# Relative position bias by way of a table in HBM, read back through overlapping rows

## The edit

The bias units are dropped. In their place the table of all distances (16 heads by 320 distances, three bf16 parts) is made by three matmuls after slot s2, written backwards by ScalarE, saved to a scratch tensor in HBM, and read back as the six bias tiles through overlapping rows. The keys of a tile come in turned order that way, so the matmuls with the identity use a turned identity. The rests of the key chunks move into other buffers, and with them the memset of c_in; some units of the values change slots; some semaphores are merged.

```diff
 SLOTS, its last two lines:
-         "b5": "t", "b6": "kbv", "c0": "v", "c1": "b", "c2": "v", "c3": "v", "c4": "v", "c5": "bbv", "c6": "v", "c7": "vvvv",
-         "d0": "v", "d1": "vvv", "m0": "vv", "m1": "vv", "m2": "vv", "m3": "vv", "m4": "v", "m5": "v"}
+         "b5": "t", "b6": "kv", "c0": "v", "c1": "v", "c2": "v", "c3": "v", "c4": "v", "c5": "vv", "c6": "v", "c7": "vvvv",
+         "d0": "v", "d1": "vvv", "m0": "vv", "m1": "vv", "m2": "vv", "m3": "v", "m4": "v", "m5": ""}
...
+        rel_rows = nc.dram_tensor("rel_rows", (3 * H, REL_N), BF16, kind="Internal").ap()      # REL_N = 320
...
 SyncE, behind the loads of f1 and f2, ahead of the key saves:
+            sp.wait_ge(ready("rel_rev"), 3)
+            for part in range(3):
+                sp.dma_start(rel_rows[part * H:part * H + H, :], rel[32 * part:32 * part + H, :]).then_inc(ready("rel_saved"), 16)
+            sp.wait_ge(ready("rel_saved"), 48)
+            for part in range(3):
+                for t in range(2):
+                    row = rel_rows[part * H:part * H + 1, 129 - 128 * t:130 - 128 * t]
+                    skewed = bass.AP(row.tensor, row.offset, [[1, 128], [REL_N, H], [1, T]])
+                    sp.dma_start(BT[:, part, t, :].rearrange("p (h q) -> p h q", h=H), skewed).then_inc(ready("bias_in"), 16)
...
         def rest(i):
-            kind, _, w = SPLIT_COLS[i]
-            return rk[:, i % 4, 0:w] if kind else r1[:, i % 2, 0:w]
+            at_col = (4736, 5248, 3600, 4112)[i % 4]
+            return scratch[:, at_col:at_col + CHUNKS[i][1]]
...
 GpSimd:
+            gp.memset(c_pg, 0.0).then_inc(ready("c_zeros"), 1)
             low_parts(0, len(SLOT_UNITS["s0"] + SLOT_UNITS["s1"] + SLOT_UNITS["s2"]))
...
-            gp.memset(c_in, 0.0).then_inc(ready("c_zeros"), 1)
-            gp.memset(c_pg, 0.0).then_inc(ready("c_zeros"), 1)
...
-            low_parts(early, len(SPLIT_COLS))
+            low_parts(early, len(CHUNKS))
+            gp.wait_ge(ready("part_low"), len(CHUNKS))
+            gp.memset(c_in, 0.0).then_inc(ready("c_zeros"), 1)
...
 TensorE, in the slots:
-                    if kind == "b":
-                        by_query = PS[:, bank, :].rearrange("p (h q) -> p q h", h=H)
-                        pe.wait_ge(ready("rb_stacked"), 3)
-                        for q in range(32 * n, 32 * n + 32):
-                            a = 128 * (q // T) - q % T + T - 1
-                            mm = pe.matmul(by_query[:, q % 32, :], bc("onehot", 96)[:, a:a + 128],
-                                           rbs[:, :], start=True, stop=True)
-                        mm.then_inc(ready("part_ps"), 1)
...
 TensorE, after slot s2:
+            pe.wait_ge(ready("rb_stacked"), 3)
+            for part in range(3):
+                r = slice(32 * part, 32 * part + 32)
+                mm = pe.matmul(PS[32 * part:32 * part + H, 7, 128:128 + REL_N], rbs[r, :], bc("onehot")[r, :], start=True, stop=True)
+            mm.then_inc(ready("rel_ps"), 1)
...
 TensorE, ahead of the first maxima:
-            pe.wait_ge(ready("part_low"), len(SPLIT_COLS))
+            pe.wait_ge(ready("bias_in"), 96)
+            pe.wait_ge(ready("rel_rev"), 4)
...
 ScalarE, after the first three chunks, ahead of the loads of weight, const and row:
+            ac.wait_ge(ready("rel_ps"), 1)
+            for part in range(3):
+                r = slice(32 * part, 32 * part + H)
+                last = PS[r, 7, 128 + REL_N - 1:128 + REL_N]
+                backwards = bass.AP(last.tensor, last.offset, [list(last.ap[0]), [-1, REL_N]])
+                ac.activation(rel[r, :], backwards, ACT.Copy).then_inc(ready("rel_rev"), 1)
+            last = bc("bident")[:, 127:128]
+            ac.wait_ge(ready("bconst_in"), 16)
+            ac.activation(turned[:, :], bass.AP(last.tensor, last.offset, [list(last.ap[0]), [-1, 128]]), ACT.Copy).then_inc(ready("rel_rev"), 1)
...
 VectorE, ahead of the copies of the turned probabilities of the first block:
+                if k == 0:
+                    ve.wait_ge(ready("part_low"), 3)
```

More of the change, by code:

```diff
@@ L79 @@
     SLOT_UNITS[_slot] = list(range(_at, len(UNITS)))
-assert [sum(k == kind for k, _ in UNITS) for kind in "bkv"] == [4, len(CHUNKS), (NT + 1) // 2]
-SPLIT_COLS = [(1, *CHUNKS[n]) if kind == "k" else (0, n * 512, 512) for kind, n in UNITS if kind != "v"]
-SPLIT_OF = {u: i for i, u in enumerate(u for u, (kind, _) in enumerate(UNITS) if kind != "v")}
+assert [sum(k == kind for k, _ in UNITS) for kind in "kv"] == [len(CHUNKS), (NT + 1) // 2]
+SPLIT_OF = {u: i for i, u in enumerate(u for u, (kind, _) in enumerate(UNITS) if kind == "k")}
+REL_N = 320
 KEY_PIECES = [(0, 5), (5, 9), (9, len(CHUNKS))]
@@ L176, in build @@
         q1r = F12f[:, 7744:7872].rearrange("p (r c) -> p r c", r=2)
-        r1 = scratch[:, 4736:5760].rearrange("p (r c) -> p r c", r=2)
-        rk = BT[:, 1:3, :, :].rearrange("p a t n -> p (a t n)").bitcast(F32).rearrange("p (r c) -> p r c", r=4)
         UP = CT[:, 0:4096]
@@ L225, in build @@
         rbr = sb("rb_rest", [96, 3, H])
+        rel = sb("rel_table", [96, REL_N], BF16)
+        turned = sb("turned_ident", [128, 128], BF16)
         at[0] = 0
@@ L253, in _ @@
                              ctx_n[a * 128:b * 128, :].rearrange("(t p) d -> p t d", p=128)).then_inc(ready(f"ctxN_in{n}"), 16)
-            sp.dma_start(F12[:, 0, :], f1).then_inc(ready("f1_in"), 16)
-            sp.dma_start(F12[:, 1, :], f2).then_inc(ready("f2_in"), 16)
+            sp.dma_start(F12[:, 0, :], f1).then_inc(ready("f_in"), 16)
+            sp.dma_start(F12[:, 1, :], f2).then_inc(ready("f_in"), 16)
+            sp.wait_ge(ready("rel_rev"), 3)
[7 more added lines that the diff above has]
+                    sp.dma_start(BT[:, part, t, :].rearrange("p (h q) -> p h q", h=H), skewed).then_inc(ready("bias_in"), 16)
             def save_keys(n):
@@ L301, in part_dst @@
         def part_dst(i, part):
[L303 to L307, removed]
+            c, w = CHUNKS[i]
+            return KP[:, part, c:c + w]
         def rest(i):
-            kind, _, w = SPLIT_COLS[i]
-            return rk[:, i % 4, 0:w] if kind else r1[:, i % 2, 0:w]
-        def as_part(ap, i):
-            return ap if SPLIT_COLS[i][0] else ap.rearrange("p (h q) -> p h q", h=H)
+            at_col = (4736, 5248, 3600, 4112)[i % 4]
+            return scratch[:, at_col:at_col + CHUNKS[i][1]]
         @block.gpsimd
@@ L329, in low_parts @@
                     gp.wait_ge(ready("part_mid"), i + 1)
-                    gp.tensor_tensor(out=part_dst(i, 2), in0=as_part(rest(i), i), in1=part_dst(i, 1),
+                    gp.tensor_tensor(out=part_dst(i, 2), in0=rest(i), in1=part_dst(i, 1),
                                      op=ALU.subtract).then_inc(ready("part_low"), 1)
@@ L395, in fill @@
                             pe.wait_ge(ready("part_rest"), SPLIT_OF[u - 3] + 1)
-                    if kind == "b":
-                        by_query = PS[:, bank, :].rearrange("p (h q) -> p q h", h=H)
-                        pe.wait_ge(ready("rb_stacked"), 3)
-                        for q in range(32 * n, 32 * n + 32):
-                            a = 128 * (q // T) - q % T + T - 1
-                            mm = pe.matmul(by_query[:, q % 32, :], bc("onehot", 96)[:, a:a + 128],
-                                           rbs[:, :], start=True, stop=True)
-                        mm.then_inc(ready("part_ps"), 1)
-                    elif kind == "k":
+                    if kind == "k":
                         c, w = CHUNKS[n]
@@ L452, in turn_probs @@
                 b, bank = order[k]
+                if k == 0:
+                    pe.wait_ge(ready("rel_rev"), 3)
                 pe.wait_ge(ready("p0"), k + 1)
@@ L497, in _ @@
             pe.matmul(PS[0:T, 0, 0:D + 1], fi("stack"), U0[:, :], start=True, stop=True).then_inc(ready("o0_ps"), 1)
-            pe.wait_ge(ready("row_in"), 16)
-            pe.wait_ge(ready("weight_in"), 16)
+            pe.wait_ge(ready("weight_in"), 48)
             pe.matmul(PS[0:T, 2, 0:D], ones_row[:, 0:T], ro("bv0"), start=True, stop=False)
@@ L560, in _ @@
             pe.wait_ge(ready("disp"), 2)
-            pe.wait_ge(ready("f1_in"), 16)
+            pe.wait_ge(ready("f_in"), 32)
             dT = c_dispT.rearrange("p e g -> p (e g)")
@@ L582, in _ @@
             pe.wait_ge(ready("inner"), 8)
-            pe.wait_ge(ready("f2_in"), 16)
+            pe.wait_ge(ready("f_in"), 32)
             for wh in range(2):
@@ L642, in max_scores @@
                             mm = pe.matmul(PS[:, bank, t * 128:t * 128 + 128], BT[:, part, t, hp * 128:hp * 128 + 128],
-                                           bc("bident"), start=False, stop=(t == 1 and part == 2))
+                                           turned[:, :], start=False, stop=(t == 1 and part == 2))
                 mm.then_inc(ready("max_scores"), 1)
@@ L666, in scores_t @@
                     for part in range(3 if near else 0):
```

(26 more changed lines are left out.)

## The computation

```python
B, S, _ = hidden_states.shape            # 1, 64, 128
K = key_value_states.shape[1]            # 6272
q = (hidden_states @ Wq).reshape(B, S, H, D).transpose(0, 2, 1, 3)
kv = (key_value_states @ Wkv).reshape(B, K, 2, H, D)
k = kv[:, :, 0].transpose(0, 2, 1, 3)
v = kv[:, :, 1].transpose(0, 2, 1, 3)
scores = jnp.einsum('bhsd,bhkd->bhsk', q, k)
rel = jnp.arange(K)[None, :] - jnp.arange(S)[:, None]
buckets = _relative_position_bucket(rel)         # 32 buckets; from distance 128 on always the last
bias = rel_bias[buckets].transpose(2, 0, 1)[None]
scores = scores + bias
attn = jax.nn.softmax(scores.astype(jnp.float32), axis=-1).astype(scores.dtype)
out = jnp.einsum('bhsk,bhkd->bshd', attn, v).reshape(B, S, E)
```

## The kernel as it stood

| What | Value |
|---|---|
| Device time, median of 3 runs | 224.05 us (218.03 to 224.4) |
| The profiled execution: device time, span | 219.75 us, 217.6 us |
| Busy share of the span: TensorE, VectorE, ScalarE, GpSimd | 88%, 64%, 45%, 11% |
| Chain that ended last: TensorE, VectorE, DMA | 61%, 23%, 2% |
| Mean granted TensorE clock, of full speed | 0.945 |
| DMA packets, bytes | 15,215, 33.83 MB |

### Its profile

One profiled execution on the slowest core, in us unless ns is written; L12 is line 12 of the kernel. 1 busy time (PEld: TensorE's weight loads), 2 busy tenths in 40 slices (PEclk: granted clock), 3 DMA queues, 4 the chain that ended last, 5 costly groups with the idle time before them and its releaser, 6 DMA issues.

```text
span 217.6 us, 5374 instructions
## 1 busy us (share of the span) xinstructions
PE 191.1 (88%) x2217; PEld 124.4 (57%) x2217; DVE 140.4 (64%) x370; ACT 98.7 (45%) x205; POOL 24.4 (11%) x32
## 2 busy tenths in 40 slices
PE   0896998965779999979999999999999998978994
PEld 0332774311466687846676768676767873344373
DVE  2276334788564545899989898989887124753831
ACT  2152501634244355516656666665747760200850
POOL 2042000634354050000000000000000000000000
PEclk9999699969675799997999999999999999999999
DMA  6999993035475553878799936992000000000000
GB/s 229 419 315 334 364 425 161 14 83 197 139 190 206 153 150 116 218 194 210 182 369 223 192 92 168 336 422 95 0 5 3 3 3 0 0 0 0 3 0 6
DMA packets 15215, 33.83 MB, mean 155 GB/s; under 512 B 1992, under 2 KB 8456, under 8 KB 14409
## 3 DMA queue, kind: packets, MB, share of 16 engines
q1 hardware_dynamic: 14614, 32.23, 47.6%
q10 hardware_dynamic: 578, 1.27, 1.6%
HBM read 28.64 MB, written 4.85 MB: 154 GB/s over the span
## 4 chain that ended last, share of the span: by engine, by line
PE 61%; DVE 23%; issue 9%; ACT 3%; DMA 2%; POOL 1%; POOLq 0%; ACTq 0%; DVEq 0%
PE PS L676 9%; PE PS L664 9%; DVE mx L1219 8%; PE PS L637 7%; PE PS L409 6%; PE PS L414 4%; PE PS L474 3%; PE PS L441 2%; DMA bconst_sb<-bconst_dram 2%; PE PS L463 2%; PE PS L803 2%; PE PS L567 2%; PE PS L667 1%; PE PS L383 1%; PE PS L692 1%
## 5 line engine op out<-in xcount | busy, mean ns | idle before, releaser
L919 ACT ACTIVATE f<-PS 128x512 f32<-128x512 f32 (+1 forms) x104 | 53.4, 573 | 32.5 <-PE PS L664 31.9
L1219 DVE TENSOR_REDUCE mx<-PS 128x1 f32<-128x512 f32 (+1 forms) x104 | 62.9, 653 | 7.2 <-PE PS L637 6.0
L676 PE MATMUL PS<-f,v_ones 128*17 128x128 f32 x784 | 27.5, 274 | 0.1
L676 PEld LDWEIGHTS PS<-f,v_ones 128*17 128x17 f32 x784 | 20.2, 97 | 4.6 <-issue 3.2
L664 PE MATMUL PS<-q_stacked,ctxN 99*128 99x128 bf16 x196 | 20.9, 225 | 1.0 <-DVE q_stacked L1199 0.8
L383 PE MATMUL PS<-bconst_sb,zeros 128*128 128x512 bf16 x56 | 15.5, 395 | 6.5 <-DMA bconst_sb<-bconst_dram 6.5
L664 PE MATMUL PS<-q_stacked,k_parts 99*128 99x128 bf16 x196 | 20.1, 219 | 0.8 <-DVE q_stacked L1199 0.5
L322 POOL TENSOR_TENSOR rstd<-vareps,first_sb 64x1 f32<-64x1 f32 x6 | 3.3, 545 | 145.3 <-DVE vareps L362 143.1
L637 PE MATMUL PS<-ctxN,q_stacked 96*128 96x512 bf16 (+1 forms) x52 | 18.5, 389 | 0.5 <-DVE mx L1219 0.5
L637 PE MATMUL PS<-k_parts,q_stacked 96*128 96x512 bf16 (+1 forms) x52 | 18.8, 369 | 0.0
L664 PEld LDWEIGHTS PS<-q_stacked,ctxN 99*128 99x128 bf16 x196 | 14.2, 100 | 7.8 <-issue 3.4
(11 more groups left out here) (261 smaller groups left out, 278.1 us busy)
## 6 DMA issues: line engine op xcount, KB each, us to landing
f<-f_dram SPq DMA_DIRECT2D x2, 2048.0 KB, 14.7
ctxT<-ctx_t_dram SPq DMA_DIRECT2D x5, 512.0 KB, 6.6
ctxN<-ctx_n_dram SPq DMA_DIRECT2D x5, 512.0 KB, 9.4
ctxT<-up_dram SPq DMA_DIRECT2D x2, 1024.0 KB, 9.1
scratch<-down_dram SPq DMA_DIRECT2D x2, 1024.0 KB, 9.8
k_rows<-k_parts SPq DMA_DIRECT2D x3, 640.0 KB
k_parts<-k_rows SPq DMA_DIRECT2D x12, 144.0 KB
k_rows<-k_parts SPq DMA_DIRECT2D x3, 512.0 KB
```

The lines of the kernel that those rows point to most:

```text
L676: mm = pe.matmul(PS[32 * i:32 * i + 17, 6 + hp % 2, 0:128], VX[:, 4 * g + i, hp, :], Pr[:, k % PROB_SLOTS, i * 128:i * 128 + 128], start=( ...
L919: ac.activation(Pr[:, k % PROB_SLOTS, 0:w], PS[:, MAX_BANKS + k % ST_BANKS, 0:w], ACT.Exp).then_inc(ready("probs"), 1)
L1219: ve.tensor_reduce(mx1[:, b, n:n + 1], PS[:, k % MAX_BANKS, 0:w], X, ALU.max).then_inc(ready("part_max"), 1)
```

## A guess before measuring

Waits mostly through TensorE bound 13 to 92 us, then VectorE's row maxima. About 1.4 us left from dropped matmuls plus 0.3 for m slots, less 0.4 for table matmuls and 0.5 in deductions: about 1 us less, 223 us, between 217 and 233.

## On the chip

The kernel now needs 1.5% more time.

The changed kernel takes 221.94 us (221.74 to 222.66, 4 runs). Its ratio to the kernel before is 1.0152, with a 95% interval from 1.0106 to 1.0198: 1.5% slower. Run again beside other variants on another chip it took 222.13 us against 219.49 us for the kernel before, a ratio of 1.0273 with an interval from 1.0169 to 1.0376. The ratios leave out executions that took over 1.5% more than the fastest of their kernel, while the medians count every execution, so by the medians the change costs less: next to nothing in the first comparison (221.82 us before) and 1.2% in the second.

A forecast was written before the change was run, and what follows sets the result against it.

The forecast's parts named there:

- The step that failed: Key saves on SyncE's queue, ending at 85 to 90 us, come in time for the last piece, needed near 92 us.
- the wrong 72 us: Before the change, the three key saves with their waits (26.1 us) were said to end near 72 us.
- a delay of 13 to 18 us: Bias tiles ahead of the key saves on SyncE's queue move the saves' end from near 72 to 85 to 90 us.
- 35 ns of a DMA engine: Estimated price of one 128 B piece; the 12,288 pieces then need 27 us and land near 64 us.
- The gain on TensorE: Chain from 13 to 92 us: 2.46 us of bias matmuls removed, about 1.4 us left after two value units move in.
- two deductions: VectorE waits for the later c_in memset, and its eight inner steps after c5 may hold matmuls; 0.5 us for both.
- The rival on the slow side: Pieces at 60 ns: tiles end near 83 us, saves and restacks near 108, kernel about 238 us; slower by over 2%: 0.32.

## Looking back

### Why the prediction was wrong

The forecast was about 1 us less, 223 us; measured was a kernel 1.5% slower. The time of 221.94 us lies in the range of 217 to 233 us, but the direction is wrong. That 223 us is so near is luck: it was counted down from 224.05 us, the median of three executions of before that lay between 218.03 and 224.4 us.

**The main cause.** SyncE issues its DMAs in order. The six loads of the bias tiles, 2,048 pieces of 128 B each, held it from 37.38 to 46.43 us with their issue alone. So the first save of key parts to HBM started at 48.31 instead of 44.02 us. Three saves and restacks (the loads that bring the saved keys back), each waiting for the one before, carried this on: the last restack was issued at 90.36 instead of 85.71 us, 4.65 us later, and its keys were used at 93.7 us. TensorE had reached them at 88.0 us, 4.3 us earlier than before (92.3 us), because it had less work ahead of them and ran 16 matmuls at twice the clock. Before the change there were about 3.2 us to spare (an estimate: the same 3.4 us from the restack's issue to the use of its keys, added to 85.71 us, give 89.1 us). Together 4.65 + 4.3 - 3.2 = 5.75 us, the wait that the trace shows. With that wait taken away, and with it the lower clock behind it (four key chunks of the maxima of two pairs of heads taken over a constant), the kernel took 0.9962 of the time before (0.9901 to 1.0023) where the change takes 1.0152. With the same bytes in whole rows, which hold SyncE for 2.73 us, it took 0.9998 (0.9940 to 1.0057).

**The step that failed** is that the last keys are needed near 92 us, and that saves which end at 85 to 90 us therefore "just fit". The last save ended at 90.3 us; but its restack then needs 3.4 us more, and the need moved to 88.0 us with the very gain that the change brings. It was taken from the trace of before and not moved along.

**That the saves ended about where they were forecast is luck**, as two errors cancel. The saves were said to end near 72 us before the change, from 26.1 us of waits. These are the waits alone; the issues of three saves and of the two restacks between them add 15.4 us, and in the trace of before the last save ended at 85.7 us. Onto the wrong 72 us came a delay of 13 to 18 us, where 4.65 us was measured. From 85.7 us the same delay would have given 99 to 104 us, too late by the forecast's own need of 92 us.

**The delay was mis-sized, and its cause was another.** The pieces were put at 35 ns of a DMA engine, an estimate, so that the tiles would land near 64 us and hold up the saves in the queue. Measured was 11.6 ns by the shares of the whole span and 13.5 ns where the pieces run nearly alone, and the last tiles landed near 50 us. What cost was not in the sum: SyncE's own time to issue. One load took 1.57 us of it in the median, near the 1.48 to 1.73 us that its 2,048 pieces need on 16 engines at these two prices. That fits an issue which goes no faster than the pieces drain, and behind a save in flight one issue took 8.46 us; what holds it inside was not tested. The Trainium skill ("DMA: Bandwidth & Descriptors", section "Anatomy of one DMA — SWDGE (gpsimd) path") calls descriptor generation small and variable, for DMAs that GpSimd issues. On SyncE's queue here a load of 128 pieces took 0.43 us to issue and one of 2,048 pieces 1.57 us. The same section of the Trainium skill says that a semaphore's wait is done by the issuing sequencer and not by the DMA engines. The trace agrees: SyncE stood 13.5 us for the saved table ahead of the six loads, and issued nothing behind it meanwhile.

**The gain on TensorE** was forecast at about 1 us. In the profile the queries were ready 3.9 us earlier, but 1.7 us of that are 16 matmuls with f1, which took 3.64 us before and 1.93 us after, at a granted clock of 0.50 and of 1.00. In two variants of the changed kernel in which they took 3.64 us as well (the six loads moved behind the first save, and moved ahead of f2) the queries were ready at 83.92 and 83.57 us against 84.87: 1.0 to 1.3 us earlier, although both had a lower clock from 45 to 60 us (0.51 against 0.77 before). So the term was about the right size. Of its two deductions, the memset of c_in that moved behind the key parts cost VectorE 0.17 us, and the eight steps of VectorE that hold the matmuls behind slot c5 0.43 us, both in the trace of after: 0.6 us together, where 0.5 us was taken off.

**The rival on the slow side** (238 us, pieces of 60 ns) named the right victims, the saves and restacks, with the wrong cause: the pieces were four to five times cheaper.

**What stays open.** With the same pieces issued between the loads of f1 and f2, in time that SyncE has to spare, the first save starts at 44.08 us, the last keys come 2.1 us earlier than in the changed kernel beside it, and the kernel took 220.51 us against 222.13. That is a gain over the change; but the median of the kernel before was 219.49 us there, with executions from 215.4 to 223.09 us, and what still separates the two was not found.

### What to carry to other kernels

Cost a DMA of many small pieces twice: in the DMA engines, and as time in which the queue that issues it can do nothing else, and then look at what stands behind it in that queue. A transfer that fits "just in time" must be measured against the moment at which it will be needed after the change, since whatever the change saves ahead of it moves that moment forward. Where saves and loads wait for each other in turn on one queue, the first start counts: here 4.3 us at the head became 4.65 us at the end. An earlier start is kept only if the first save runs as fast as before: with the six loads moved ahead of the load of f2, 4.45 us at the head were 2.4 us at the end.

### What was not expected of the hardware

A piece of 128 B cost 11.6 to 13.5 ns of a DMA engine, about a ninth of the 113 ns of a mean packet of 2.2 KB before. The issue of the same six loads held SyncE for 9.05 us with little else in the DMA engines, for 12.60 us behind the load of f1, and for 17.42 us behind a key save. The 16 matmuls with f1 took 3.64 us in some executions and 1.92 to 1.93 us in others with the same instructions, at a granted clock of 0.50 and of 1.00, so a gain of 1 us ahead of them cannot be read from one pair of profiles without the granted clock.
